# Loads of the head in one queue by need, and identity products ahead of the FFN chain, in a fused attention and FFN kernel

### What is the reference?

```python
def reference(x, ctx_512, ...):
    x = x + xattn(_layernorm(x), ctx_512, ...)
    x = x + ffn(_layernorm(x), ...)
    return x

def xattn(hidden_q, kv_c, Wq, w_kc_q, w_kc_kv, W_qr, W_kr, Wo):
    q_hk = (hidden_q @ Wq.T).reshape(b, s, H, K)
    q_big = einsum('bshk,hkq->bshq', q_hk, w_kc_q)
    kv_rope = kv_c * cos[None] + _rotate_half(kv_c) * sin[None]
    q_r = einsum('bshq,hqr->bhsr', q_big, W_qr)
    k_r = einsum('bld,hdr->bhlr', kv_rope, W_kr)
    attn = softmax(einsum('bhsr,bhlr->bhsl', q_r, k_r), axis=-1)
    ctx_c = einsum('bhsl,bld->bhsd', attn, kv_rope)
    ctx_lat = einsum('bhsd,hkd->bshk', ctx_c, w_kc_kv)
    return ctx_lat.reshape(b, s, H * K) @ Wo.T

def ffn(x, ...):
    thought = layer_norm(x, in_gamma, in_beta)[:, -1, :] @ agg_w + agg_b
    for _ in range(4):
        t = layer_norm(thought, pn_gamma, pn_beta)
        t = gelu(t @ d1_w + d1_b)
        thought = thought + (t @ d2_w + d2_b)
    broadcast = (thought @ bc_w + bc_b)[:, None, :]
    out = x + sigmoid(x @ gate_w + gate_b) * broadcast
    return layer_norm(out, out_gamma, out_beta)
```

### What does the change do?

Of the head: `x`, the tables, the first keys and `wq` move from SyncE's queue to ScalarE's, in the order coefficients (first 128 rows), half of x, coefficients (the other 64 rows), the other half of x, tables, keys, `wq`; SyncE loads the rest once `wq` is in. The first fold goes over all pairs with the first rows, then with the others. The statistics of x come in two halves of four batches, the transposes of `bwt` ahead of those of x, and the key fold starts one batch later and waits for `wq` alone. The memsets go from VectorE to GpSimd, one after the other.

Of the end: GpSimd makes the first half of `u_all` before the root of the last batch, the identity products of batches 2 and 3 stand before the FFN chain, the products of the gate follow steps 0 and 1 instead of 1 and 2, and the statistics of batch 7 and the variances stand ahead of the multiplication of batch 1 by gamma, the second coefficients ahead of that of batch 2.

```diff
 @block.sync
-            for b in range(0, B, 2):
-                sp.dma_start(xv[:, b:b + 2], x[b:b + 2].rearrange("b (s p) m -> p b s m", p=128)).then_inc(in_x[b // 2], 16)
-            sp.dma_start(wqs, wq).then_inc(in_wb, 16)
...
-            sp.dma_start(sinn[:, :, :].rearrange("p t d -> p (t d)"), sin_n).then_inc(in_tab, 16)
-            sp.dma_start(cosn[:, :, :].rearrange("p t d -> p (t d)"), cos_n).then_inc(in_tab, 16)
-            sp.wait_ge(pads, 1)
-            load_keys(0)
-            sp.dma_start(wkrs, wkr_t).then_inc(in_wb, 16)
+            sp.wait_ge(in_wb, 16)
+            sp.dma_start(wkrs, wkr_t).then_inc(in_wr, 16)
             sp.dma_start(wos, wo_t).then_inc(in_wc, 16)
             sp.dma_start(wkckvs, wkckv).then_inc(in_wc, 16)
 @block.gpsimd
+            def pad(ap, value):
+                nonlocal padded
+                if padded:
+                    pool.wait_ge(pads, padded)
+                pool.memset(ap, value).then_inc(pads, 1)
+                padded += 1
+            pad(raw[:, KT - 1, :], 0.0)
...
             pool.wait_ge(pv_done, B * TB)
+            pool.wait_ge(kept, 2 * (B - 1))
+            pool.wait_ge(x_saved, B - 1)
+            normalised_again(range(B * ST // 2))
             inverse_root(B - 1)
...
-            for i in range(B * ST):
-                pool.tensor_scalar(u_all[:, i * DM:(i + 1) * DM], xs[:, i * DM:(i + 1) * DM], rs_all[:, i:i + 1],
-                                   nm_all[:, i:i + 1], ALU.mult, ALU.add).then_inc(u_ready, 1)
+            normalised_again(range(B * ST // 2, B * ST))
 @block.scalar
             act.dma_start(wkcq1, wkcq_t[0:128]).then_inc(in_wa, 16)
             act.dma_start(wqr1, wqr[0:128]).then_inc(in_wa, 16)
-            act.dma_start(wkcq2[0:DCQ - 128], wkcq_t[128:DCQ]).then_inc(in_wa, 16)
-            act.dma_start(wqr2[0:DCQ - 128], wqr[128:DCQ]).then_inc(in_wa, 16)
+            load_x(0)
+            load_x(2)
+            act.dma_start(wkcq2[0:DCQ - 128], wkcq_t[128:DCQ]).then_inc(in_wa2, 16)
+            act.dma_start(wqr2[0:DCQ - 128], wqr[128:DCQ]).then_inc(in_wa2, 16)
+            load_x(4)
+            load_x(6)
+            act.dma_start(sinn[:, :, :].rearrange("p t d -> p (t d)"), sin_n).then_inc(in_tab, 16)
+            act.dma_start(cosn[:, :, :].rearrange("p t d -> p (t d)"), cos_n).then_inc(in_tab, 16)
+            act.wait_ge(pads, 1)
+            act.dma_start(raw[:, 0:KT - 1, :], kv[0]).then_inc(in_raw, 16)
+            act.dma_start(raw[0:LAST, KT - 1, :], kv_last[0]).then_inc(in_raw, 16)
+            act.dma_start(wqs, wq).then_inc(in_wb, 16)
...
+            x_deviation(0)
             copy_bwt(0)
-            act.wait_ge(ln, 3)
-            act.activation(sd_f[:, :], ve_f[:, :], ACT.Sqrt).then_inc(ln_dev, 1)
             act.wait_ge(ln, 5)
             normalise_x(0)
             copy_bwt(1)
+            x_deviation(1)
+            for i in range(2):
+                copy_bw(i)
+            act.wait_ge(ln, 10)
             for b in range(B):
...
-                if b < 2:
-                    copy_bw(b)
-                elif b % 2:
-                    copy_m1(b // 2 - 1)
-            copy_m1(3)
+                if b in (5, 7):
+                    copy_m1((b - 5) // 2)
+            for i in range(2, 4):
+                copy_m1(i)
 @block.tensor
-            pe.wait_ge(in_wa, 64)
+            pe.wait_ge(in_wa, 32)
             for p in range(NP):
...
+            pe.wait_ge(in_wa2, 32)
+            for p in range(NP):
...
+            for b in range(2):
+                pe.wait_ge(fold_copied, b + 1)
+                for p in range(4 * b, 4 * b + 4):
+                    mm = pe.transpose(ps_s[:, b, (p % 4) * DK:(p % 4 + 1) * DK], bwt[:, p, :], ident[:, :])
+                mm.then_inc(fold, 1)
             for b in range(B):
...
-                if b == 2:
-                    pe.wait_ge(in_wb, 32)
-                if b >= 2:
-                    fold_keys(b - 2)
-            for p in range(NP - 2, NP):
+                if b == 3:
+                    pe.wait_ge(in_wb, 16)
+                if b >= 3:
+                    fold_keys(b - 3)
+            for p in range(NP - 3, NP):
                 fold_keys(p)
             pe.wait_ge(dve_const, 2)
+            pe.wait_ge(in_wr, 16)
...
+            pe.wait_ge(mx_read, B * NP * MX_OPS)
+            for b in (2, 3):
+                add_u(b)
             turn(0, w8)
...
             for k in range(K_STEPS):
                 if k:
-                    add_u((2, 3, 0)[k - 1])
+                    if k == 3:
+                        add_u(0)
                     pe.wait_ge(gelu8, 2 * k)
...
-                if k in (1, 2):
-                    gate_mm(B - 1, ps_m[:, 1, :], (k - 1,))
+                if k < 2:
+                    gate_mm(B - 1, ps_m[:, 1, :], (k,))
 @block.vector
...
+            x_statistics(0)
             normalise_x(0)
             normalise_x(1)
+            x_statistics(1)
...
             stats_of(6)
-            finish_batch(1)
             stats_of(7)
             variances(1)
-            finish_batch(2)
+            finish_batch(1)
             coefficients(1)
-            for b in range(3, B):
+            for b in range(2, B):
                 finish_batch(b)
```

More of the change, by code:

```diff
@@ L168, in build_xattn_ffn @@
         in_x = [sem(f"in_x{i}") for i in range(B // 2)]
-        in_small, in_wa, in_wb, in_wc, in_tab, in_raw, in_gate, in_ffn, in_dw, in_row = (
-            sem(s) for s in ("in_small", "in_wa", "in_wb", "in_wc", "in_tab", "in_raw", "in_gate", "in_ffn", "in_dw", "in_row"))
+        in_small, in_wa, in_wa2, in_wb, in_wr, in_wc, in_tab, in_raw, in_gate, in_ffn, in_dw, in_row = (
+            sem(s) for s in ("in_small", "in_wa", "in_wa2", "in_wb", "in_wr", "in_wc", "in_tab", "in_raw", "in_gate", "in_ffn", "in_dw", "in_row"))
         pads, dve_const = sem("pads"), sem("dve_const")
@@ L249, in _ @@
             sp.dma_start(ident[:, :], ident_in).then_inc(in_small, 16)
-            xv = xs[:, :].rearrange("p (b s m) -> p b s m", b=B, s=ST)
-            for b in range(0, B, 2):
-                sp.dma_start(xv[:, b:b + 2], x[b:b + 2].rearrange("b (s p) m -> p b s m", p=128)).then_inc(in_x[b // 2], 16)
-            sp.dma_start(wqs, wq).then_inc(in_wb, 16)
             def load_keys(n):
@@ L348, in _ @@
         def _(pool):
+            padded = 0
+            def pad(ap, value):
[5 more added lines that the diff above has]
+            pad(raw[:, KT - 1, :], 0.0)
+            pad(pr_last[64:128, :], 0.0)
+            pad(plo_last[64:128, :], 0.0)
+            for i in range(2):
+                pad(k3[i][:, :, ONE:ONE + 1], 1.0)
+                pad(k_hx[i][64:128, :], 0.0)
+            for i in range(2):
+                for r in MAX_ROWS:
+                    pad(k_hx[i][r:r + 1, :], SC)
+            for i in range(4):
+                pad(qq[i][64:128, 1, :], 0.0)
+            pad(negm[:, :, :], 0.0)
+            pad(consts[:, 0, :], -0.5)
+            pad(consts[:, 1, :], -1.0)
             def keys(n, par, k):
@@ L407, in _, with normalised_again @@
             pool.wait_ge(pv_done, B * TB)
+            def normalised_again(tiles):
+                for i in tiles:
+                    pool.tensor_scalar(u_all[:, i * DM:(i + 1) * DM], xs[:, i * DM:(i + 1) * DM], rs_all[:, i:i + 1],
+                                       nm_all[:, i:i + 1], ALU.mult, ALU.add).then_inc(u_ready, 1)
+            pool.wait_ge(kept, 2 * (B - 1))
+            pool.wait_ge(x_saved, B - 1)
+            normalised_again(range(B * ST // 2))
             inverse_root(B - 1)
@@ L433, in _, with load_x @@
             act.dma_start(wqr1, wqr[0:128]).then_inc(in_wa, 16)
-            act.dma_start(wkcq2[0:DCQ - 128], wkcq_t[128:DCQ]).then_inc(in_wa, 16)
-            act.dma_start(wqr2[0:DCQ - 128], wqr[128:DCQ]).then_inc(in_wa, 16)
+            xv = xs[:, :].rearrange("p (b s m) -> p b s m", b=B, s=ST)
+            def load_x(b):
+                act.dma_start(xv[:, b:b + 2], x[b:b + 2].rearrange("b (s p) m -> p b s m", p=128)).then_inc(in_x[b // 2], 16)
+            load_x(0)
[10 more added lines that the diff above has]
+            act.dma_start(wqs, wq).then_inc(in_wb, 16)
             def copy(out_, in_, **kw):
@@ L471, in normalise_x, with x_deviation @@
                                bias=nm_f[:, i:i + 1], scale=rs_f[:, i:i + 1]).then_inc(xn_act, 1)
+            def x_deviation(half):
+                r = slice(half * HR, (half + 1) * HR)
+                act.wait_ge(ln, 5 * half + 3)
+                act.activation(sd_f[:, r], ve_f[:, r], ACT.Sqrt).then_inc(ln_dev, 1)
+            x_deviation(0)
             copy_bwt(0)
-            act.wait_ge(ln, 3)
-            act.activation(sd_f[:, :], ve_f[:, :], ACT.Sqrt).then_inc(ln_dev, 1)
             act.wait_ge(ln, 5)
@@ L674, in fold_out, with first_fold @@
                     mm.then_inc(fold, 1)
-            pe.wait_ge(in_wa, 64)
+            def first_fold(p):
```

(31 more changed lines are left out.)

### What did one profiled run look like?

One profiled execution on the slowest core, in us unless ns is written; L12 is line 12 of the kernel. 1 busy time (PEld: TensorE's weight loads), 2 busy tenths in 40 slices (PEclk: granted clock), 3 DMA queues, 4 the chain that ended last, 5 costly groups with the idle time before them and its releaser, 6 DMA issues.

```text
span 1046.9 us, 34149 instructions
## 1 busy us (share of the span) xinstructions
PE 988.1 (94%) x14490; PEld 637.8 (61%) x14490; DVE 883.4 (84%) x1143; ACT 677.2 (65%) x1287; POOL 803.9 (77%) x534
## 2 busy tenths in 40 slices
PE   5799999999999999999999999999999999999584
PEld 3446666656666666666666666666666666666374
DVE  7789899797979989798979898898979897988536
ACT  2666766566657766576657666676657665668335
POOL 0579978887889978897879888797889786877523
PEclk9999999999999999999999999999999999999657
DMA  9421111111101111011101111011111130110002
GB/s 335 140 55 27 37 34 43 19 33 33 43 19 28 37 29 44 22 35 34 43 21 37 28 43 28 22 38 29 42 23 38 31 108 19 27 27 8 6 2 81
DMA packets 79374, 45.70 MB, mean 44 GB/s; under 512 B 43831, under 2 KB 75758, under 8 KB 78774
## 3 DMA queue, kind: packets, MB, share of 16 engines
q1 hardware_dynamic: 68534, 36.96, 13.6%
q10 hardware_dynamic: 10688, 6.56, 2.2%
HBM read 17.13 MB, written 2.10 MB: 18 GB/s over the span
## 4 chain that ended last, share of the span: by engine, by line
PE 87%; DVE 5%; ACT 3%; DMA 2%; ACTq 2%; issue 1%; SPq 0%; DVEq 0%
PE ps_s L877 17%; PE ps_s L878 16%; PE ps_o L792 10%; PE ps_m L735 9%; PE ps_o L795 9%; PE ps_o L802 9%; PE ps_x L723 4%; PE ps_x L819 4%; ACTq L517 2%; ACT big L555 1%; DMA plo_all<-wkr_t_dram 1%; PE ps_x L757 1%; PE ps_x L848 1%; DVE mx L1123 1%; PE ps_m L743 1%
## 5 line engine op out<-in xcount | busy, mean ns | idle before, releaser
L233 POOL TENSOR_TENSOR plo_all<-big 128x1024 f16<-128x1024 f32 x320 | 614.5, 1934 | 152.8 <-ACT big L555 150.0
L555 ACT ACTIVATE big<-ps_s 128x512 f32<-128x512 f32 x768 | 451.6, 598 | 259.8 <-PE ps_s L878 225.6
L1123 DVE TENSOR_REDUCE mx<-ps_m 128x2 f32<-128x1024 f32 x384 | 452.1, 1217 | 61.9 <-PE ps_m L735 58.9
L877 PE MATMUL ps_s<-qq,k_hl 128*128 128x512 f16 (+1 forms) x832 | 317.1, 381 | 7.3 <-ACT big L555 6.8
L878 PE MATMUL ps_s<-qq,k_hx 128*128 128x512 f16 (+1 forms) x832 | 316.3, 380 | 0.0
L792 PEld LDWEIGHTS ps_o<-k,big 128*128 128x128 bf16 x3072 | 181.2, 98 | 133.4 <-issue 23.9
L792 PE MATMUL ps_o<-k,big 128*128 128x65 f16 x3072 | 219.3, 193 | 1.9 <-DVE ctx_m L1152 1.8
L802 PE MATMUL ps_o<-k,plo_all 128*128 128x65 f16 x3072 | 218.6, 193 | 1.7 <-POOL plo_all L233 0.8
L795 PE MATMUL ps_o<-k,big 128*128 128x64 f16 x3072 | 219.3, 193 | 0.0
L233 DVE TENSOR_TENSOR plo_all<-big 128x512 f16<-128x512 f32 x128 | 160.9, 1257 | 0.9 <-ACT big L555 0.9
L802 PEld LDWEIGHTS ps_o<-k,plo_all 128*128 128x128 f16 x3072 | 144.8, 97 | 1.9 <-POOL plo_all L233 0.9
(11 more groups left out here) (211 smaller groups left out, 937.6 us busy)
## 6 DMA issues: line engine op xcount, KB each, us to landing
qq<-q_hi SPq DMA_DIRECT2D x128, 32.0 KB, 1.9
qq<-q_hi ACTq DMA_DIRECT2D x128, 32.0 KB, 1.9
qq<-q_lo SPq DMA_DIRECT2D x128, 32.0 KB, 1.9
tables<-kv_dram SPq DMA_DIRECT2D x8, 384.0 KB
xs<-x_dram SPq DMA_DIRECT2D x4, 512.0 KB, 12.8
big<-wq_dram SPq DMA_DIRECT2D x1, 2048.0 KB, 14.6
big<-wo_t_dram SPq DMA_DIRECT2D x1, 2048.0 KB, 18.4
tables<-d_w_dram SPq DMA_DIRECT2D x2, 1024.0 KB, 7.0
```

Source lines behind the costliest of these rows:

```text
L233: eng.tensor_tensor(lo[0:r, c], p[0:r, c], hi[0:r, :], ALU.subtract).then_inc(done, 1)
L555: act.activation(probs(t)[0:r, :], ps_s[0:r, (p * KT + t) % 2, :], ACT.Exp, scale=1.0 / SC).then_inc(p_done, 1)
L877: pe.matmul(ps_s[0:r, j % 2, :], k_hl[par][:, c], qq[p % 4][:, 0, :], start=True, stop=False)
L1123: dve.tensor_reduce(mx[:, col:col + 9:8], ps_m[:, i:i + 2, :], AX.X, ALU.max).then_inc(mx_read, 1)
```

### What were the times without the change?

| what | us or share |
|---|---|
| median of the timed runs | 1047.16 |
| the profiled execution | 1048.71 |
| its span in the profile | 1046.9 |
| TensorE (PE) busy | 988.1 (94%) |
| VectorE (DVE) busy | 883.4 (84%) |
| GpSimd (POOL) busy | 803.9 (77%) |
| ScalarE (ACT) busy | 677.2 (65%) |

### Did it help?

Change in run time: -0.26%.

The kernel with the change takes 1045.44 us (median of 13 runs, 1042.66 to 1047.14) against 1047.55 us (13 runs, 1046.54 to 1049.95) of the kernel before: ratio 0.9974, 95% interval 0.9966 to 0.9981. That is 2.7 us less, between 2.0 and 3.6; 7.1 were forecast.

A forecast was written before the change was run, and what follows sets the result against it. The prediction took the chain that sets the end to bound the kernel, in the head through the load of `wkr_t`: 1047.2 - 4.4 (head) - 1.7 - 1.0 (end) = 1040.1 us, 1037 to 1044.5 in 8 of 10 cases.

The forecast's parts named there:

- the key fold starts 2.9 us earlier: Head: the key fold, waiting for `wq` alone and no longer for `wkr_t`, starts 2.9 us earlier.
- `wq` in at 24 us: Head: at the earlier rates the 7.8 MB up to and including `wq` are in at about 24 us.
- Four batches instead of five behind the start of the fold: Head: four batches of x instead of five stand behind the fold's start, about 1.5 us less.
- The keys' part: Head: GpSimd's memsets end before the keys (0.4 MB, loaded ahead of `wq`) are in; nothing was counted for them.
- taking two products with the identity out of the chain: End, between FFN steps: identity products of 1.12 and 1.71 us leave the chain; of 2.8 us, 1.7 counted.
- having one multiply less before the second coefficients: End, last normalisation: a gamma multiply (0.59) goes, the coefficient operation (1.23) shortens, later multiplies keep part: 1.0 us less.
- 4.4 us in the head: Head: 2.9 us from the earlier key fold plus about 1.5 us from fewer batches behind it.
- 2.7 at the end: End: 1.7 us between FFN steps and 1.0 us before the second coefficients.
- The rival that the prediction named: Head: one queue at 221 to 258 GB/s, `wq` at 33 us, about 1049 us total; no separate chance given.

### Why the prediction failed in the head and held at the end

**The main cause.** The loads that the change brings forward or lets pass did not set the head; the chain of the eight batches of x did. Each batch waits for its normalisation, half on ScalarE and half on VectorE, and for the copy and the subtraction of the batch two before it, and the key fold is woven between them. With the change the transposes of batch 0 start at 21.30 us instead of 21.90 and those of batch 7 at 33.34 instead of 33.60: the eight batches took 12.0 us instead of 11.7. Behind the last one stand 16 products of the key fold (1.88 us) instead of 12 (1.45), since the fold starts one batch later, and the first scores come at 53.80 instead of 53.52. With nothing but the wait for `wkr_t` taken out of the kernel before, the first scores came at 53.52 us, unchanged, and the time was 1047.67 us against 1047.68; the coefficient loads came 0.4 us later in that execution, so the wait may be worth that much, but not the 2.9 us that were forecast.

**The step that failed: the key fold starts 2.9 us earlier because a load of 13.94 us stands in the chain of waits.** The kernel before lets the key fold wait for `wq` and `wkr_t` together; the prediction took it that the wait for `wkr_t` holds TensorE and the fold behind it. But the chain follows back from what came last, and shows the whole time from issue to landing; it does not say how long the engine stood. The waits of TensorE in the kernel before give 0.9 us for that load. Those 0.9 us were slack besides: the next batches of x were not normalised earlier, so that TensorE, let through, waited for VectorE instead. With the change the fold starts at 27.30 us, later than the 26.96 before, behind the transposes of batch 3. Nor was `wq` in at 24 us, as the forecast had it from the rates: it came at 26.5, while in the kernel before it had been in at 21.9, so that the new order brought the load that the fold needs 4.6 us later.

**Four batches instead of five behind the start of the fold, 1.5 us less.** The count was right, the conclusion was not: the batches ahead of it have to be done as well, and they could start only 0.6 us earlier. The second half of the coefficients came in only at 15.9 us, where all of them had been in at 11.9, since half of x was ahead of it in the one queue, and TensorE had no work for 4.4 us. The second half of the fold and the coefficients' transposes then took 5.4 us, to 21.3, at a granted clock of 0.50, which is 1.2 GHz. The clock stayed there until about 31.5 us, so that a group of four products took 1.05 us where the kernel before needed about 0.6 in these batches; the prediction has no term for this. With products added that kept TensorE busy over that wait, batch 0 started at 19.09 us and the first scores came at 51.99; part of that goes with earlier loads, 0.85 us with the products, by one profiled execution each. The eight batches still took 12.5 us, because TensorE, at full clock, now waited for their normalisation. With all coefficients loaded ahead of x, batch 0 started at 19.18 us, but batch 1 only at 23.01, behind the second half of the statistics, and the first scores came at 53.14.

**The keys' part was counted as free.** Loaded earlier, the keys let GpSimd begin its rotation at 21.81 us instead of 25.94, and VectorE's normalisation of batch 2 beside it took 1.07 us where it had taken 0.40; it ended at 24.83 us, and the transposes of batch 2 began at 24.93. With `wq` ahead of the tables and the keys, the rotation began at 25.35 us, the normalisation took 0.40, and batches 0 to 7 took 10.2 us instead of 12.0. Against the head of the change alone, which had nearly the same landings of x, batch 7 came 2.3 us earlier: 0.8 us of this lie where VectorE had been slow, and 1.4 where TensorE's groups took 0.65 to 0.81 us instead of 1.12; that the second follows from the first was not tried. So an engine off the chain, fed earlier, slowed the one on the chain, by 0.8 us. That kernel took 1042.19 us against 1047.68, ratio 0.9950 (0.9935 to 0.9966), the lowest ratio of all; its first scores and its end account for 3.1 of the 5.5 us, and the rest is open.

**The end: the mechanism was right, one of two sizes off.** From the last batch's residual sum to the last sum of the FFN chain it took 39.7 us before and 37.9 after: 1.75 us, forecast 1.7 for taking two products with the identity out of the chain. Two other kernels with the end of before needed 39.0 and 39.9 us for it, all with the new end 37.9 to 38.0, so that it agrees this closely is in part luck. In the last normalisation, from the first coefficients to the end of the second it took 7.63 us before and 5.98 after, 1.65 less: the multiply by gamma (0.59) went, and the coefficient operation lost its delay (1.23 us before, 0.18 after). From there to the last sum with x it took 6.29 us before and 7.45 after: VectorE has that multiply still to do and ends the chain, so 1.16 are given back. That leaves 0.5, where 1.0 was forecast for having one multiply less before the second coefficients: what the following multiplies take back, 1.16 us, was put too low. With the end alone put into the kernel before it took 1045.78 us against 1048.21 (ratio 0.9975). The whole end is 2.6 us shorter in one profiled execution with the change and 1.2 to 1.7 in four others. TensorE's clock returns at different times in the sums with the identity (its mean is 1.00 in one execution and 0.58 in another, 6 to 9 us behind the last FFN sum), and from that sum to the first coefficients it took 14.4 us in the first execution, 15.2 to 15.7 in the four others, and 14.75 before.

**The sum.** Forecast were 4.4 us in the head and 2.7 at the end; measured were between 0.3 us lost and 1.0 gained in the head (first scores at 53.80 and 52.84 in two executions with the head of the change, 53.52 and 53.89 in two with that of before; timed, the head alone took 1046.35 us against 1048.21, 0.6 to 2.8 less), and 1.2 to 2.6 at the end; the timed difference is 2.7, from 2.0 to 3.6. The rival that the prediction named, a queue at 221 to 258 GB/s all along, did not come: the one queue moved 343 to 458 GB/s in the long loads, though only 191 to 208 from 10.5 to 15 us, with x and the 64 rows of the coefficients in it.

### What carries over to other kernels?

A load in the chain of waits is worth no more than the idle time that the engine's own waits show for it, and even that only if what stands behind it in the engine's queue is ready earlier too; ask for each batch in the pipeline what else it waits for. A transfer put earlier also starts the engine that it feeds earlier: look at what that engine does to its neighbours there, and load what the chain needs next, not what can be used next. A load split in halves can leave its engine without work between them.

### What did the runs show of the hardware?

VectorE's normalisation of 128 x 256 float32 (one tensor operand, out and in SBUF) took 0.40 us alone; beside GpSimd's products of the same memory some took 0.40 too, most 0.5 to 1.31 us; its subtractions that read PSUM stayed at 0.69 us. The Trainium skill, "SBUF — State Buffer", section "Who interferes with whom", says that a `tensor_scalar` can run in a mode that takes the port pair shared with GpSimd, and that whoever comes second stands for the whole instruction; the traces agree for most of them, as with 0.40 against 1.07 us for batch 2.

The granted clock of the windows view is not to be read alone in the first 25 us: in the kernel before it stands at 1.00 from 22 to 24 us, while a group of four transposes takes 1.06 us, as at 0.50 in the kernel after, and 0.66 only from 25.37 on. The durations decide. The Trainium skill, "TensorE: Matmul & The Clock Gate", section "Seeing it yourself", warns that the clock's trace events are not always reliable; whether an event was wrong here, or none was recorded yet, no run shows.

The rounds from the first scores to the last batch's residual sum, which the change does not touch but for GpSimd's last 3 us, took from 918.8 to 922.4 us in the eight kernels profiled. A difference of 2 us between two profiled executions is thus no evidence by itself; the head and the end have to be read at their own marks.
